# One decoder layer on one core: the order of the seam between cross-attention and feed-forward, and three batches normalised by VectorE

### What does this kernel compute?

```python
def reference(x, ctx_1024, fside_BxSx2_0, ...):          # x [16, 128, 512] fp32, ctx [16, 128, 256]
    x = x + _L0_attn_ref(_layernorm(x), Wq, Wk, Wv, Wo, bo)           # linear attention, 32 heads of 64
    x = x + _L0_xattn_ref(_layernorm(x), ctx_1024, pos, pos, ...)     # softmax attention, 32 heads of 16, axial rope
    x = x + _L0_ffn_ref(_layernorm(x), gu_packed, gu_scales, down_packed, down_scales)
    return x

def _L0_ffn_ref(x, gate_up_packed, gate_up_scales, down_packed, down_scales):
    # weights: 4-bit codes, eight to an int32; nib = w >> 4*j & 15; value = LUT[nib] * scale of its group of 128
    w_gu   = _dequant_fp4(gate_up_packed, gate_up_scales, 128)        # [2 * 1408, 512]
    w_down = _dequant_fp4(down_packed, down_scales, 128)              # [512, 1408]
    gate, up = split(einsum('bsh,oh->bso', x, w_gu))
    h = silu(gate) * up
    y = einsum('bsi,hi->bsh', h, w_down)
    return y / sqrt(mean(y * y, axis=-1, keepdims=True) + 1e-6)

def _layernorm(x, axis=-1, eps=1e-05):
    return (x - mean) / sqrt(var + eps)
```

### What was edited?

The lists of the seam are put in another order, and some work changes its engine. Batches 0, 1 and 2 of the feed-forward's layer norm are normalised by VectorE (`normalise`) and no more by ScalarE (`normalise_early`); batch 3 stays on ScalarE. The gate and up cast of chunk 3 goes from GpSimd to ScalarE. The four `cut_bits` of some chunks stand apart from their `join_code`, and in the steps of the first pass they stand two and two, behind group 4 and behind group 7, where they had stood one by one behind groups 3, 4, 6 and 7. The statistics of the last three batches, and the variances of the third and fourth four batches, go from the seam to steps 7 to 11, and `ln.pool` for them to behind steps 11 and 12. TensorE waits for the last batch's residual sum only ahead of the first down product of step 2, and no more ahead of step 2.

```diff
--- before.py
+++ after.py
@@ -1684,9 +1684,10 @@
         self.turn_last_k(pe, 3)
         self.project_out(pe, z, range(3, 6))
         ffn.turn_x(pe, 1)
-        self.project_out(pe, z, range(6, 12))
-
+        self.project_out(pe, z, range(6, 9))
         ffn.turn_gate_up(pe, 0)
+        self.project_out(pe, z, range(9, 12))
+
         self.logits(pe, b, 1, 3)
         self.logits_t(pe, a, 0, 2)
         self.weigh_values(pe, a, 0, 1)
@@ -1725,12 +1726,13 @@
         ffn.group(pe, 0, 7)
         self.weigh_values(pe, b, 1, 3)
         ffn.start_step(pe, 1)
-        for q in range(3):
+        for q in range(2):
             ffn.group(pe, 1, q)
         self.turn_out(pe, b, 1)
-        ffn.group(pe, 1, 3)
+        for q in range(2, 4):
+            ffn.group(pe, 1, q)
+        self.turn_attn(pe, b, False)
         ffn.turn_gate_up(pe, 3)
-        self.turn_attn(pe, b, False)
         for q in range(4, 6):
             ffn.group(pe, 1, q)
         self.project_out(pe, b, range(12))
@@ -1746,20 +1748,17 @@
         self.copy_q_cols(act, b, 1, 0)
         self.copy_k_cols(act, b, 1, 0)
         ffn.copy_scales(act)
-        ffn.normalise_early(act, 0)
         self.exponential(act, z, 3)
         self.copy_max(act, a)
         ffn.x_high(act, 0)
         self.copy_q_cols(act, b, 1, 1)
         self.copy_k_cols(act, b, 1, 1)
-        ffn.normalise_early(act, 1)
         self.copy_out(act, z, 1)
         self.copy_q_cols(act, b, 1, 2)
         self.copy_k_cols(act, b, 1, 2)
-        ffn.normalise_early(act, 2)
         self.exponential(act, a, 0)
+        self.attn_high(act, z)
         self.copy_v(act, b, 1)
-        self.attn_high(act, z)
         self.copy_q_cols(act, b, 1, 3)
         self.exponential(act, a, 1)
         self.copy_k_cols(act, b, 1, 3)
@@ -1771,20 +1770,21 @@
         self.copy_out(act, a, 0)
         ffn.x_high(act, 2)
         self.exponential(act, a, 3)
-        ffn.down_high(act, 0)
         self.copy_max(act, b)
         ffn.x_high(act, 3)
         self.copy_out(act, a, 1)
+        ffn.down_high(act, 0)
         ffn.place_gate_up(act, 1)
         for i in range(2):
             ffn.first_group(act, 0, i)
         self.exponential(act, b, 0)
+        self.attn_high(act, a)
         ffn.down_high(act, 1)
-        self.attn_high(act, a)
         self.exponential(act, b, 1)
         self.exponential(act, b, 2)
         self.copy_out(act, b, 0)
         ffn.place_gate_up(act, 2)
+        ffn.cast_gate_up(act, 3)
         self.exponential(act, b, 3)
         ffn.load_silu(act)
         ffn.down_high(act, 2)
@@ -1807,55 +1807,60 @@
         self.measure_output(dve, z - 1)
         ffn.start_vector(dve)
         self.scale_heads(dve, z, 0)
+        ffn.normalise(dve, 0)
         ffn.ln.factors(dve, 0)
         self.maxima(dve, b, 0)
+        for j in range(4):
+            ffn.cut_bits(dve, 0, j)
         ffn.x_low(dve, 0)
+        ffn.join_code(dve, 0)
         self.maxima(dve, b, 1)
-        ffn.ln.variances(dve, 1)
+        ffn.normalise(dve, 1)
         self.scale_heads(dve, z, 1)
-        ffn.code(dve, 0)
+        ffn.normalise(dve, 2)
         self.attn_low(dve, z)
         self.maxima(dve, b, 2)
         ffn.code(dve, 1)
         ffn.x_low(dve, 1)
 
-        self.add_output(dve, z)
         self.maxima(dve, b, 3)
         self.split_max(dve, b)
+        self.add_output(dve, z)
+        self.scale_heads(dve, a, 0)
         ffn.x_low(dve, 2)
-        self.scale_heads(dve, a, 0)
-        ffn.code(dve, 2)
+        for j in range(4):
+            ffn.cut_bits(dve, 2, j)
+        ffn.x_low(dve, 3)
         ffn.down_low(dve, 0)
-        ffn.x_low(dve, 3)
-        self.measure_output(dve, z)
         self.scale_heads(dve, a, 1)
-        ffn.code(dve, 3)
-        ffn.ln.variances(dve, 2)
+        ffn.join_code(dve, 2)
         self.attn_low(dve, a)
         ffn.add_group(dve, 0, 2)
         ffn.down_low(dve, 1)
         ffn.add_group(dve, 0, 3)
-        ffn.code(dve, 4)
+        ffn.ln.variances(dve, 1)
+        ffn.code(dve, 3)
         ffn.add_group(dve, 0, 4)
+        self.scale_heads(dve, b, 0)
         self.add_output(dve, a)
-        self.scale_heads(dve, b, 0)
         ffn.add_group(dve, 0, 5)
+        for j in range(4):
+            ffn.cut_bits(dve, 4, j)
         ffn.add_group(dve, 0, 6)
         ffn.down_low(dve, 2)
         ffn.add_group(dve, 0, 7)
-        self.measure_output(dve, a)
         self.scale_heads(dve, b, 1)
         for q in range(2, 4):
             ffn.add_group(dve, 1, q)
         self.attn_low(dve, b)
         for q in range(4, 6):
             ffn.add_group(dve, 1, q)
-        ffn.code(dve, 5)
+        ffn.join_code(dve, 4)
         self.add_output(dve, b)
         ffn.add_group(dve, 1, 6)
         ffn.down_low(dve, 3)
         ffn.add_group(dve, 1, 7)
-        self.measure_output(dve, b)
+        ffn.code(dve, 5)
 
     BATCHES, MEASURED = (0, 12, 16), 36
 
@@ -2309,6 +2314,8 @@
         m = 0
         for q in range(self.GROUPS):
             self.group(pe, n, q)
+            if n == 2 and q == 0:
+                pe.wait_ge(self.attention.added, done(self.NB - 1))
             if n >= 2:
                 self.downs(pe, n - 2, range(m, m + share[q]))
                 m += share[q]
@@ -2426,24 +2433,21 @@
         decodes = self.decodes(n + 2)
         if n >= 1 and self.batch_turned(n - 1) is not None and not self.decodes(n + 1):
             self.x_low(dve, self.batch_turned(n - 1))
-        self.add_group(dve, n, 2)
-        self.add_group(dve, n, 3)
+        for q in range(2, 5):
+            self.add_group(dve, n, q)
         if decodes:
-            self.cut_bits(dve, c + self.AHEAD + 2, 0)
-        self.add_group(dve, n, 4)
-        if decodes:
-            self.cut_bits(dve, c + self.AHEAD + 2, 1)
+            for j in range(2):
+                self.cut_bits(dve, c + self.AHEAD + 2, j)
         self.add_group(dve, n, 5)
         if self.decodes(n):
             self.down_low(dve, c + self.AHEAD)
         self.add_group(dve, n, 6)
-        if decodes:
-            self.cut_bits(dve, c + self.AHEAD + 2, 2)
         self.add_group(dve, n, 7)
         if decodes and self.batch_turned(n) is not None:
             self.x_low(dve, self.batch_turned(n))
         if decodes:
-            self.cut_bits(dve, c + self.AHEAD + 2, 3)
+            for j in range(2, 4):
+                self.cut_bits(dve, c + self.AHEAD + 2, j)
             self.join_code(dve, c + self.AHEAD + 2)
         if tb >= 1 and c == 6:
             self.mean_squares(dve, self.PARTS[tb - 1])
@@ -2484,17 +2488,17 @@
             pool.affine_select(out=self.ident16[:, :], in_=self.ident16[:, :], compare_op=ALU.not_equal, fill=1.0, base=0,
                                pattern=[[-1, P]], channel_multiplier=1).then_inc(self.ident16_made, 1)
             self.ln.pool(pool, 0)
-            for c in range(4):
+            for c in range(3):
                 self.cast_early(pool, c)
                 self.scale_down(pool, c)
-            for q in range(1, 3):
-                self.ln.pool(pool, q)
+            self.scale_down(pool, 3)
+            self.ln.pool(pool, 1)
             self.pool_step(pool, 1)
             self.scale_down(pool, 4)
-            self.pool_step(pool, 2)
-            self.ln.pool(pool, 3)
-            for n in range(3, STEPS):
+            for n in range(2, STEPS):
                 self.pool_step(pool, n)
+                if n in range(11, 13):
+                    self.ln.pool(pool, n - 9)
             for i in range(self.PASSES - 1, len(self.PARTS)):
                 self.invert_rms(pool, i)
 
@@ -2510,7 +2514,6 @@
 
         @block.tensor
         def _(pe):
-            pe.wait_ge(self.attention.added, done(NB - 1))
             for n in range(2, STEPS):
                 self.tensor_step(pe, n)
             self.downs(pe, STEPS - 2, range(12))
@@ -2518,11 +2521,14 @@
 
         @block.vector
         def _(dve):
-            self.vector_step(dve, 2)
-            dve.wait_ge(self.attention.measured, NB)
-            self.ln.variances(dve, 3)
-            for n in range(3, STEPS):
+            for n in range(2, STEPS):
                 self.vector_step(dve, n)
+                if n in range(7, 10):
+                    self.attention.measure_output(dve, NB + n - 10)
+                elif n in range(10, 12):
+                    if n == 10:
+                        dve.wait_ge(self.attention.measured, NB)
+                    self.ln.variances(dve, n - 8)
             self.multiply(dve, STEPS - 1)
             dve.wait_ge(self.h_lo, STEPS - 1)
             self.h_low(dve, STEPS - 1)
```

### What did one profiled run look like?

How to read it: one execution, slowest core, us unless ns; L and a number is a source line. 1 busy time by engine, 2 the same in 40 slices (tenths; PEclk the granted TensorE clock), 3 DMA queues, 4 the chain that set the end, 5 groups by cost and what they waited for, 6 DMA issues and landing times.

```text
span 1537.3 us, 25710 instructions
## 1 busy us (share of the span) xinstructions
PE 1502.0 (98%) x9310; PEld 1242.6 (81%) x9310; DVE 856.0 (56%) x1800; ACT 576.0 (37%) x1105; POOL 495.0 (32%) x331
## 2 busy tenths in 40 slices
PE   6999999999999999999999999999999889999998
PEld 5888888888888888888888778888888667887886
DVE  4633343334443334533344677777766998676766
ACT  4331212211211212211121266666666666444453
POOL 2441203004004003021040265444442646464533
PEclk9999999999999999999999999999999999999999
DMA  5110100101001001001000100000000000000001
GB/s 171 56 55 1 56 1 1 56 0 52 4 2 56 0 1 55 1 2 62 1 1 0 42 10 10 9 9 5 9 6 9 16 11 1 1 3 26 28 1 55
DMA packets 35328, 34.00 MB, mean 22 GB/s; under 512 B 12164, under 2 KB 27539, under 8 KB 35223
## 3 DMA queue, kind: packets, MB, share of 16 engines
q1 hardware_dynamic: 35222, 32.60, 6.6%
HBM read 27.87 MB, written 4.19 MB: 21 GB/s over the span
## 4 chain that ended last, share of the span: by engine, by line
PE 93%; DVE 4%; issue 2%; ACT 1%; DMA 0%; POOL 0%; SPq 0%; DVEq 0%; ACTq 0%
PE c_ps_g L2260 10%; PE a_kv_ps L50 8%; PE a_kv_ps L52 8%; PE a_kv_ps L51 8%; PE c_ps_y L2276 7%; PE b_ps_x L822 6%; PE a_q_ps L50 4%; PE a_q_ps L52 4%; PE a_q_ps L51 4%; PE a_last_ps L50 4%; PE a_last_ps L52 4%; PE a_last_ps L51 4%; PE a_kvm_ps L408 4%; PE a_num_ps L417 4%; PE b_ps_s L879 3%; PE b_ps_l L895 2%
## 5 line engine op out<-in xcount | busy, mean ns | idle before, releaser
L540 DVE COPY a_kv_diag<-a_kvm_ps 64x130 f32<-64x130 f32 x256 | 74.4, 290 | 451.7 <-PE a_kvm_ps L408 449.9
L2357 DVE SCALAR_TENSOR_TENSOR c_acc<-c_ps_g,c_gu_s,c_acc 128x512 f32<-128x512 f32 x264 | 192.1, 749 | 67.5 <-ACT c_acc L2327 34.9
L314 ACT ACTIVATE a_k_rows<-a_kv_ps 128x256 f32<-128x256 f32 x128 | 49.1, 384 | 398.4 <-PE a_kv_ps L52 398.4
L277 POOL TENSOR_TENSOR a_odd<-raw,ones 128x1024 fp32r<-128x1024 f32 (+1 forms) x12 | 29.2, 2464 | 270.3 <-PE a_last_ps L52 270.3
L563 DVE TENSOR_TENSOR x<-x,a_last_ps 128x512 f32<-128x512 f32 x128 | 88.0, 688 | 32.0 <-PE a_last_ps L52 31.6
L329 ACT ACTIVATE a_q_cols<-a_q_ps 128x512 f32<-128x512 f32 x64 | 38.1, 598 | 177.4 <-PE a_q_ps L52 177.4
L50 PE MATMUL a_kv_ps<-even,a_h_colsh 128*128 128x512 f32 x256 | 103.0, 402 | 0.0
L52 PE MATMUL a_kv_ps<-even,a_h_colsl 128*128 128x512 f32 x256 | 101.2, 395 | 0.0
L51 PE MATMUL a_kv_ps<-even,a_h_colsh 128*128 128x512 f32 x256 | 100.8, 394 | 0.0
L50 PE MATMUL a_kv_ps<-a_odd,a_h_colsh 128*128 128x512 f32 x256 | 100.2, 391 | 0.0
L52 PE MATMUL a_kv_ps<-a_odd,a_h_colsl 128*128 128x512 f32 x256 | 99.8, 390 | 0.0
(11 more groups left out here) (403 smaller groups left out, 3962.9 us busy)
## 6 DMA issues: line engine op xcount, KB each, us to landing
raw<-in_L_attn_Wk SPq DMA_DIRECT2D x8, 512.0 KB, 4.9
raw<-in_L_attn_Wv SPq DMA_DIRECT2D x8, 512.0 KB, 6.2
raw<-in_L_attn_Wq SPq DMA_DIRECT2D x8, 512.0 KB, 3.7
raw<-in_L_attn_Wo SPq DMA_DIRECT2D x8, 512.0 KB, 6.7
x<-in_x SPq DMA_DIRECT2D x3, 1024.0 KB, 11.2
out_x<-x SPq DMA_DIRECT2D x3, 1024.0 KB, 4.2
normed<-in_ctx SPq DMA_DIRECT2D x16, 128.0 KB, 2.1
raw<-in_L_xattn_Wq SPq DMA_DIRECT2D x1, 1024.0 KB, 5.3
```

Of the source, the lines that this page charges most:

```text
L540: ins = dve.tensor_copy(kv_diag[p][at, :, AUG * e:AUG * (e + 1)], kvm_ps[at, 0:PAIRS * 2 * AUG].rearrange("p (j e) -> p j e", j=PAIRS) [:, ...
L2357: dve.scalar_tensor_tensor(acc, self.psum("group", n, q), self.gu_s[:, a, n % self.C, k:k + 1], acc, ALU.mult, ALU.add).then_inc(self.summ ...
```

### How fast was the old version?

| | before |
|---|---|
| median of 3 runs | 1539.08 us (1538.08 to 1540.44) |
| profiled execution | 1539.11 us, span 1537.3 us |
| PE busy | 1502.0 us, 98% of the span |
| DVE busy | 856.0 us, 56% |
| ACT busy | 576.0 us, 37% |
| POOL busy | 495.0 us, 32% |
| chain that ended last | PE 93%, DVE 4%, issue 2%, ACT 1% |

### What happened to the run time?

Faster: a run takes 0.9% less time than it did.

| | before | after |
|---|---|---|
| median | 1539.76 us (1538.08 to 1540.60, 4 runs) | 1525.93 us (1524.33 to 1526.38, 4 runs) |
| span of the profiled execution | 1537.3 us | 1523.0 us |
| PE busy | 1502.0 us | 1497.8 us |
| DVE busy | 856.0 us | 846.7 us |
| POOL busy | 495.0 us | 490.1 us |

The ratio is 0.991 (95% interval 0.9892 to 0.9927): 13.8 us less, where 5.3 us less had been forecast and the range ended at 1529. In the profiles it is 14.3 us: TensorE's idle time is 10.1 us less and its busy time 4.2 us less.

What follows compares the result with a forecast made beforehand. TensorE was taken as the bound, so only its pauses could go: 2.5 us of the long wait, 1 of clock, 0.8 at the last residual sum, about 2 of small waits, less 1, giving 1533.8 us (range 1529 to 1539.5).

Steps and rivals of the forecast that it cites:

- What bounds the kernel: Whole kernel: TensorE bounds it, busy 98% of the span; VectorE ends nearly every one of its waits in the seam.
- Cuts stretch when they meet GpSimd: In the seam, eight bit cuts took 1.43 us at 1189.70 but 3.72 us at 1193.78, where GpSimd was casting.
- The sum for the interleaved seam: Ahead of the 2.9 us wait: about 2 us of small waits go, and 0.8 us at the last residual sum.
- the last residual sum: First group of step 2: TensorE's wait of 0.8 us for this sum should be dropped.
- new waits: Waits added by the normalisations and the paired cuts, expected to give back about 1 us.
- The long pause and the clock: TensorE's 2.9 us wait for a late low part: about 2.5 us should go, with 1 us of clock behind it.
- Paired cuts as a cost: Two cuts in a row, charged together with the normalisations about 1 us of new waits.
- its case for a slower kernel: Cuts behind group 4 meet GpSimd in all seven decoding steps, about 1 us each: about 1541 us; chance of slower 0.09.
- The three normalisations: Added to VectorE, estimated from its other passes over a batch at about 0.7 us each.
- The moved statistics: Three statistics and two variances leave the seam; they cost nothing where they go, since VectorE has slack there.

### Why was the prediction right in direction and wrong in size?

The main cause is the one that the prediction named, and it was worth more than twice as much. In the kernel before, VectorE was full in the seam and in the first decoding steps, and its bit cuts were held by GpSimd's instructions: the 88 cuts took 29.5 us there and 19.2 us in the kernel after. The delay went on to TensorE, which waits for VectorE to empty its banks. With the paired cuts alone, an edit that only moves cuts, the pause of 2.9 us shrank to 0.47 us and the kernel took 1530.5 us in place of 1539.6. The change has two shares that nearly add up: the new order of the interleaved seam alone gave 6.4 us, and the paired cuts with the moved statistics alone 8.2 us, of 13.8 us in all.

- **What bounds the kernel: right in the seam.** The waits of TensorE in the seam ended with VectorE, and they went: the pauses from 1170 to 1250 us went from 7.8 us to 1.8 us.
- **Cuts stretch when they meet GpSimd: right, and shown.** With GpSimd's casts cut from 3.8 us to 0.66 us and every list in its old order, the same eight cuts took 2.51 us in place of 3.72. With the seam's cuts put back to their old places in the changed kernel, they took 3.71 us again and the kernel 1530.11 us in place of 1525.93. The prediction named the cast alone; half of the stretch of those eight cuts came from it, and half from the scaling of the down codes behind it.
- **The sum for the interleaved seam: this is the step that failed.** The prediction took the pauses of two stretches, 1190 to 1210 and 1250 to 1270, gave the seam ahead of the long pause 2 us and the last residual sum 0.8 us, and took 1 us off for new waits: 1.8 us. In the profiles the last residual sum came 7.5 us earlier, and the new seam alone gave 6.4 us. The pauses at 1170 to 1190 and at 1210 to 1250 are 0.81 + 1.54 + 1.71 = 4.1 us, of which the prediction had only the 0.8 us of the last residual sum, and 3.1 us of them went; from 1190 to 1210 another 2.9 us of 3.7 went. The shares that were counted were discounted without a reason from the rows.
- **The long pause and the clock: right mechanism, too small.** Forecast were 2.5 us of the pause and 1 us of clock. The pause was 2.9 us, and the granted clock of 0.91 over the 20 us around and behind it is up to 1.8 us; both went whole, and the two steps around the pause became 5.6 us shorter (20.5 and 14.9 us).
- **Paired cuts as a cost: wrong in sign.** The prediction charged them, with the normalisations, 1 us of new waits, and its case for a slower kernel (1541 us) rested on them. By themselves they made the kernel 9.1 us faster by the medians, and 7.0 us by the profiles from ahead of the seam on: four cuts that had met three GpSimd instructions (1.39 + 2.57 us) met one (1.07 us), and the pause of 2.9 us shrank to 0.47 us. The later steps of decoding became shorter too, with the full change by 0.42 us in one and by between nothing and 0.75 us in the next three. The prediction put these steps at nothing; the lead grew by 1.9 us from chunk 6 to the end. It read TensorE's 98% as TensorE at its pace; in one of these steps VectorE was busy for 7.95 of 7.98 us, and the step became shorter when VectorE was relieved. The three normalisations, put at 0.7 us each, took 0.54, 1.35 and 1.20 us.
- **The moved statistics: right that they cost nothing where they went, wrong on their weight.** TensorE was busy for 130 of 130 us from 1270 to 1400 us in the kernel after. Alone they gave 7.1 us (5.8 us in the profiles from ahead of the seam on), because they moved both engines' work so that the cuts ahead of the long pause met less of GpSimd's. They and the paired cuts remove the same pause: leaving the pairs out of the full change gives 1526.95 us, leaving the statistics out 1527.2 us, about 1 us each, which the intervals hardly tell from nothing; in the profiles it is 3.2 and 2.3 us.

### What carries over to other kernels?

Before an estimate of a change of order, sum the pauses of the bounding engine over the whole stretch that is reordered, and add steps in which another engine is busy from end to end, even where TensorE shows 98%, as a step with TensorE busy for 7.79 of 7.98 us could still become 0.42 us shorter. Look at the spread of one instruction's durations: where the same VectorE instruction takes 0.24 us in one place and 1.39 us in another, line its start up with GpSimd's instructions one by one, and put such instructions together, in GpSimd's pauses. A sum over a group can mislead: eight cuts took 3.72 us, which is also the rest of the cast and eight bare cuts, but five of the eight ran while the cast was under way. When several edits remove one chance meeting, each looks large alone and small when left out last; only kernels with a group of edits in and the rest out show what adds up.

### What did the runs show of the hardware?

- A VectorE bit cut (128x192, uint32) takes 0.24 us at the least and took up to 1.39 us; eight in a row took 1.43 us without GpSimd and 3.72 us when GpSimd's cast of 3.85 us had begun 1.56 us before and its scaling of 1.33 us followed. Of two cuts in a row, the second waited for a GpSimd instruction that had begun while the first was held: 2.57 us for two.
- GpSimd's cast did not hold cuts for all of its 3.85 us: in the kernel before, five cuts within it took 0.25 us each. And GpSimd is held in its turn: an instruction of 1.28 us took 1.90 us when it began among eight cuts.
- The sums with a PSUM operand did not stretch in this way: VectorE's 264 group sums took 734 to 753 ns in the kernel before and 732 to 753 ns in the kernel after, however they fell against GpSimd.
- A pause of 2.9 us of TensorE was followed by a stretch at 1.2 GHz; 1.5 us of pause were followed by one too, at about 908 us in every kernel. The latter stretch was not equally long in every execution. In the profiled execution of the kernel with only the statistics moved, it filled 910 to 920 us at a granted clock of 0.50, and from 905 to 920 its windows show

```profile
905.00:920.00 15.00, 13.47 (x101) 10.66 (x100) 11.63 (x16) 6.52 (x10) 9.51 (x6) 0.58 0.04 10
```

  where the kernel before shows

```profile
905.00:920.00 15.00, 13.15 (x129) 9.70 (x128) 14.24 (x23) 8.37 (x14) 9.70 (x6) 0.89 0.04 10
```

  The first lost 0.42 x 15 = 6.3 us of clock and the second 0.11 x 15 = 1.7 us. By its place this difference of some 5 us can't come from the change, and executions of the kernel before differ by as much among themselves (1536.5 to 1542.8 us in one round). That is why a gain of some us is read here from a row behind that stretch as well as from the medians.
